# Three gathers in flight and one-hot blocks on GpSimd in a recommendation tower

### Which function is being tuned?

```python
e = jnp.stack([tbl_0[ids[:, 0]], tbl_1[ids[:, 1]], ..., tbl_39[ids[:, 39]]], axis=1)
...
xi = x[:, idx_i, :]
xj = x[:, idx_j, :]
t = jnp.einsum('bpe,pef->bpf', xi, W)
p = jnp.einsum('bpf,bpf->bp', t, xj)
h = p @ dense_w + dense_b
mu = jnp.mean(h, axis=-1, keepdims=True)
var = jnp.mean(jnp.square(h - mu), axis=-1, keepdims=True)
out = (h - mu) * jax.lax.rsqrt(var + LN_EPS) * gamma + beta
...
h = jnp.concatenate([z, dense_ctx], axis=1)
h = jnp.maximum(h @ W_top1 + b_top1, 0.0)
h = jnp.maximum(h @ W_top2 + b_top2, 0.0)
y = h @ W_top3
```

### What was edited?

A gather i waits for gather i - 3 instead of i - 1, up to i = 24; from 25 on it waits for its forerunner as before. The semaphores are now counted round by three instead of one for each group. After gathers 1, 3, 5, ... 23 GpSimd makes one of 12 one-hot blocks (letter L in MAKERS) with the same compare as VectorE; VectorE keeps 23 blocks and ScalarE 19. The transposes of a gathered group stand one duo earlier in VectorE's order, ahead of both halves of the duo. PICKED_BY and VECTOR_AT are set anew. The loads are as they were.

```diff
--- before.py
+++ after.py
@@ -37,8 +37,8 @@
 PICK_AT = [sum(PICK_V[:g]) for g in range(PG + 1)]
 V_MAX = max(PICK_V)
 BLOCKS = [(g, v) for g in range(PG) for v in range(PICK_V[g])]
-MAKERS = ("VVVAAVVV", "AVVVVVVA", "VAAVVVAV",
-          "VVVVVVAAVV", "AVVAVVVVVA", "AAAAAAAAAA")
+MAKERS = ("VLVAVVVA", "VVVVVLAV", "AVVAVVVL",
+          "VALVVVVVVL", "AAAAAAALLL", "ALLAAAALLA")
 
 TURNS = PER_CORE // 32
 
@@ -53,8 +53,8 @@
 DUOS = NP // 2
 FIRST = [min(n for n, p in enumerate(PAIRS) if s in p[1:]) // 2 for s in range(GROUPS)]
 
-PICKED_BY = [16, 27, 35, 42, 44, 44, 47, 47, 50, 50, 51, 54, 54, 54, 54, 54, 54, 54, 54, 54, 54, 54, 54, 54, 54]
-VECTOR_AT = [0, 0, 0, 0, 0, 0, 0, 0, 0, 0, 0, 0, 0, 0, 0, 0, 0, 1, 1, 1, 1, 1, 1, 1, 1, 2, 2, 2, 2, 2, 2, 3]
+PICKED_BY = [16, 29, 36, 36, 37, 37, 45, 46, 47, 49, 49, 54, 54, 54, 54, 54, 54, 54, 54, 54, 54, 54, 54, 54, 54]
+VECTOR_AT = [0, 0, 0, 0, 0, 0, 0, 0, 0, 0, 0, 0, 0, 0, 0, 0, 1, 1, 1, 1, 1, 1, 1]
 
 DIAG = ((((0, 0), (0, 1), (0, 2), (1, 3)), ((3, 0), (2, 1), (2, 2), (2, 3))),
         (((1, 0), (1, 1), (3, 2), (0, 3)), ((2, 0), (3, 1), (1, 2), (3, 3))))
@@ -66,6 +66,8 @@
 
 T_BANKS = 6
 U_RING = 8
+AHEAD = 3
+SPACED = 25
 HOT_RING = 10
 WIDE_RING = 4
 
@@ -91,6 +93,11 @@
 def turn(d, r):
 
     return SLOTS * d + r
+
+
+def landed(i, k):
+
+    return sum(m % AHEAD == k % AHEAD for m in range(i + 1))
 
 
 def half_at(n):
@@ -177,7 +184,7 @@
             return t_ps[:, M1 + m, 0, :]
 
         index_in, early_in = sem("index_in"), sem("early_in")
-        gathered = [sem(f"gathered{s}") for s in GATHER_S]
+        gathered = [sem(f"gathered{k}") for k in range(AHEAD)]
         table_in = [[sem(f"table_in{g}_{part}") for part in range(2)] for g in range(PG)]
         wide_in = [sem(f"wide_in{g}") for g in range(PG)]
         w_in = [sem(f"w_in{i}") for i in range(len(W_CUTS) - 1)]
@@ -185,6 +192,7 @@
         dense_in, y_out = sem("dense_in"), sem("y_out")
         index_ok, cols_ok, pick_ok = sem("index_ok"), sem("cols_ok"), sem("pick_ok")
         hot_dve, hot_square, hot_act, hot_used = sem("hot_dve"), sem("hot_square"), sem("hot_act"), sem("hot_used")
+        hot_pool = sem("hot_pool")
         warm_ok = sem("warm_ok")
         zeroed, eps_ok = sem("zeroed"), sem("eps_ok")
         t_ok, u_ok, summed = sem("t_ok"), sem("u_ok"), sem("summed")
@@ -212,20 +220,34 @@
 
         @block.gpsimd
         def _(pool):
+            def hots(g, v):
+                n = block_no(g, v)
+                pool.wait_ge(wide_in[g], 16)
+                if n >= HOT_RING:
+                    pool.wait_ge(hot_used, n - HOT_RING + 1)
+                nc.gpsimd.tensor_scalar(hot[:, n % HOT_RING, :], wide[:, g % WIDE_RING, :], row_of(g, v, 0), None,
+                                        ALU.is_equal).then_inc(hot_pool, 1)
+
+            mine = [b for b in BLOCKS if maker(*b) == "L"]
+            pool.wait_ge(early_in, 16)
             for j in range(GG):
 
                 if j < 2:
                     pool.wait_ge(index_ok, j + 1)
                 for n in range(TURNS):
-
-                    if n:
-                        pool.wait_ge(gathered[j], 16 * n)
-                    elif j:
-                        pool.wait_ge(gathered[j - 1], 16 * TURNS)
+                    i = TURNS * j + n
+
+                    ahead = AHEAD if i < SPACED else 1
+                    if i >= ahead:
+                        pool.wait_ge(gathered[(i - ahead) % AHEAD], 16 * landed(i - ahead, i - ahead))
                     pool.indirect_dma_start(
                         x_rows[:, j, n, :], None, table,
                         bass.IndirectOffsetOnAxis(ap=index[:, j, n:n + 1], axis=0),
-                    ).then_inc(gathered[j], 16)
+                    ).then_inc(gathered[i % AHEAD], 16)
+
+                    at, odd = divmod(TURNS * j + n - 1, 2)
+                    if odd == 0 and 0 <= at < len(mine):
+                        hots(*mine[at])
 
         @block.sync
         def _(sp):
@@ -360,7 +382,8 @@
 
             def cols(s):
                 j = GATHER_S.index(s)
-                dve.wait_ge(gathered[j], 16 * TURNS)
+                for k in range(AHEAD):
+                    dve.wait_ge(gathered[k], 16 * landed(TURNS * (j + 1) - 1, k))
                 nc.vector.transpose(x_cols[:, s, :], x_rows[:, j, :, :].rearrange("p n e -> p (n e)")).then_inc(cols_ok, 1)
 
             nc.vector.memset(hid1[:, 0, :], 0.0).then_inc(warm_ok, 1)
@@ -377,11 +400,10 @@
                 for at, b in zip(VECTOR_AT, [b for b in BLOCKS if maker(*b) == "V"]):
                     if at == d:
                         hots(*b)
+                for s in GATHER_S:
+                    if FIRST[s] == d + 2:
+                        cols(s)
                 multiply(d, 0)
-
-                for s in GATHER_S:
-                    if FIRST[s] == d + 1:
-                        cols(s)
                 multiply(d, 1)
 
             dve.wait_ge(consts_in, 16)
@@ -403,7 +425,7 @@
                 if v == 0 and g >= 2:
 
                     pe.wait_ge(pick_ok, g)
-                pe.wait_ge(hot_dve if maker(g, v) == "V" else hot_act, hots_made(g, v))
+                pe.wait_ge({"V": hot_dve, "A": hot_act, "L": hot_pool}[maker(g, v)], hots_made(g, v))
                 ring = block_no(g, v) % HOT_RING
                 for r in range(SLOTS):
                     last = nc.tensor.matmul(pick_ps(g)[r * EMB:(r + 1) * EMB, :], tables_sb[:, PICK_AT[g] + v, r * EMB:(r + 1) * EMB],
```

### Where does the old version spend its time?

The page is one execution under the profiler, slowest core; times in us unless marked ns, Lnnn a source line. Parts: engine busy times, 40 slices in busy tenths (PEclk is TensorE's granted clock), DMA queues, the critical chain, the costliest instruction groups (busy, mean ns, idle before and its releaser), DMA issues.

```text
span 155.7 us, 3370 instructions; the slowest of 8 cores (150.5 to 155.7 us)
## 1 busy us (share of the span) xinstructions
PE 108.5 (70%) x1488; PEld 59.2 (38%) x1488; DVE 83.9 (54%) x95; ACT 52.8 (34%) x59; POOL 31.0 (20%) x36
## 2 busy tenths in 40 slices
PE   6449978958992004999405999989910059999973
PEld 5224623524440003455103456534600034546771
DVE  2069949997530003878304779969920036994211
ACT  3069796969108999970000020000000000001120
POOL 0203011020202043223242424242242400000000
PEclk9965999996999555899985799999996555999999
DMA  3899999999999500000000000000000000000000
GB/s 49 198 282 337 225 242 325 236 267 177 210 256 392 206 13 4 8 8 4 13 4 8 4 13 4 8 8 8 8 4 8 4 4 0 4 0 6 0 0 0
DMA packets 5846, 13.83 MB, mean 89 GB/s; under 512 B 1480, under 2 KB 2632, under 8 KB 5576
## 3 DMA queue, kind: packets, MB, share of 16 engines
q1 hardware_dynamic: 4368, 12.55, 29.8%
q0 software_dynamic: 1024, 0.53, 2.6%
q10 hardware_dynamic: 440, 0.55, 1.6%
HBM read 13.62 MB, written 0.00 MB: 87 GB/s over the span
## 4 chain that ended last, share of the span: by engine, by line
DMA 73%; PE 16%; issue 7%; DVE 2%; POOL 1%; ACT 0%; POOLq 0%; DVEq 0%
DMA x_rows<-in_table,index 71%; PE h_ps L469 5%; PE t_ps L420 5%; PE t_ps L543 2%; DMA early_sb<-in_early 2%; PE t_ps L506 1%; POOL x_rows L225 1%; DVE hid L393 0%; PE t_ps L521 0%; PE t_ps L424 0%; DVE ln_rstd L389 0%; DVE hid L395 0%; DVE x_cols L364 0%; PE t_ps L514 0%; PE picked_ps L532 0%
## 5 line engine op out<-in xcount | busy, mean ns | idle before, releaser
L351 DVE TENSOR_TENSOR u<-t_ps,x_cols 128x1024 f32<-128x1024 f32 x50 | 58.2, 1213 | 16.3 <-PE t_ps L420 11.1
L420 PE MATMUL t_ps<-x_cols,w_sb 32*128 32x256 f32 x360 | 35.2, 458 | 35.1 <-issue 21.3
L225 POOL DMA_INDIRECT x_rows<-in_table,index x32 | 30.8, 963 | 93.2 <-DMA x_rows<-in_table,index 89.5
L420 PEld LDWEIGHTS t_ps<-x_cols,w_sb 32*128 32x128 f32 x360 | 22.0, 211 | 48.2 <-issue 30.4
L409 PE MATMUL picked_ps<-hot,tables_sb 128*32 128x256 f32 x368 | 25.4, 419 | 7.2 <-DVE hot L332 4.2
L275 ACT ACTIVATE hot<-wide,early_sb 128x1024 f32<-128x1024 int32 x22 | 25.0, 1137 | 14.3 <-PE picked_ps L409 7.7
L469 PE MATMUL h_ps<-u,dw 128*16 128x256 f32 x400 | 29.8, 416 | 0.0
L332 DVE TENSOR_SCALAR hot<-wide,early_sb 128x1024 f32<-128x1024 int32 x32 | 21.6, 745 | 5.6 <-DMA wide<-in_pick_ids 5.6
L278 ACT ACTIVATE hot<-hot 128x1024 f32<-128x1024 f32 x22 | 23.3, 1058 | 0.7
L364 DVE STREAM_TRANSPOSE x_cols<-x_rows 128x256 f32<-128x256 f32 x4 | 1.8, 445 | 34.8 <-DMA x_rows<-in_table,index 34.8
L409 PEld LDWEIGHTS picked_ps<-hot,tables_sb 128*32 128x32 f32 x368 | 12.5, 121 | 19.7 <-issue 11.2
(11 more groups left out here) (35 smaller groups left out, 20.0 us busy)
## 6 DMA issues: line engine op xcount, KB each, us to landing
wide<-in_pick_ids SPq DMA_DIRECT2D x6, 512.0 KB, 12.7
tables_sb<-in_pick_tables SPq DMA_DIRECT2D x6, 320.0 KB, 17.0
dw<-in_dense_w SPq DMA_DIRECT2D x4, 304.0 KB
w_sb<-in_w_pairs SPq DMA_DIRECT2D x1, 1216.0 KB, 26.6
tables_sb<-in_pick_tables SPq DMA_DIRECT2D x4, 256.0 KB, 11.5
w_sb<-in_w_pairs SPq DMA_DIRECT2D x1, 960.0 KB, 21.6
w_sb<-in_w_pairs SPq DMA_DIRECT2D x1, 704.0 KB, 16.2
consts_sb<-in_consts SPq DMA_DIRECT2D x1, 562.0 KB, 26.9
```

The lines of the kernel that those rows point to most:

```text
L225: pool.indirect_dma_start(x_rows[:, j, n, :], None, table, bass.IndirectOffsetOnAxis(ap=index[:, j, n:n + 1], axis=0),).then_inc(gathered[ ...
L351: nc.vector.tensor_tensor(u[:, n % U_RING], t_ps[:, bank:bank + 2], x.to_broadcast([128, 2, 2, PER_CORE]), ALU.mult).then_inc(u_ok, 1)
L420: return nc.tensor.matmul(t_ps[:, bank, k, :], w_sb[rows, at:at + ROW], x_cols[rows, a, :], start=True, stop=True)
```

### What were the times without the change?

| what | value |
| --- | --- |
| time, median of 3 runs | 156.76 us (156.74 to 157.28) |
| time of the profiled execution | 157.75 us |
| its span on the slowest core | 155.7 us (cores 150.5 to 155.7) |
| TensorE busy, matmuls | 108.5 us (70%) |
| VectorE busy | 83.9 us (54%) |
| ScalarE busy | 52.8 us (34%) |
| GpSimd busy | 31.0 us (20%) |
| chain that ended last: DMA of the gathers | 71% of the span |
| bytes moved by DMA | 13.83 MB |

### What happened to the run time?

The edit saved 12.8% of the run time.

The changed kernel takes 136.85 us (median of 4, 136.16 to 138.46) against 156.75 us before on the same chip: a ratio of 0.872, 95% interval 0.868 to 0.876, so 12.8% or 20 us less. The profiled execution took 136.93 us, and its slowest core's span is 135.1 us (cores 130.5 to 135.1). A ratio with an interval leaves out executions in which one die was disturbed; the other ratios compare medians of all executions.

A forecast was written before the change was run, and what follows sets the result against it. It took GpSimd's 32 one-at-a-time gathers as the bound. With three in flight: duo 4 near 48 us, duos 51, TensorE blocks about 5, ending 17.7, giving 122; clock and waits 5, span to time 1: 128 us, range 121 to 141.

The forecast's parts named there:

- the likeliest case of 128: Whole kernel: 122 us from the summed path, some 5 for clock and waits, 1 between span and time.
- gathers that share the loaded DMA engines by turns: Rival, gathers during loads: only seven land by 57 us, gathers end near 111; 141 us; no chance of its own given.
- The gathers set the end: GpSimd's string of 32 gathers, each issued after the former landed, bounds the kernel; last lands at 125.9 of 155.7 us.
- The 8.75 us under the loads are latency, not a share of bandwidth: Gathers of 16 KB during the big loads: with three under way, about three times as many land.
- The last seven gathers end around 80 to 90 us, ahead of need: End of the gather string: last seven stay one at a time, 18 us, yet end before duo 20 wants them.
- the rival that made the kernel slower: GpSimd needs 5 us per block of 1024 columns; gathers end near 137 us, time 168 us; slower given 0.05.
- dated the need by duo 20: Late duos: the last gathers are wanted only at duo 20, after they end around 80 to 90 us.
- VectorE saves 7 us on nine blocks fewer: VectorE's one-hot blocks: nine fewer at 0.745 us each, mostly early, offsetting a GpSimd block that comes late.
- VectorE and TensorE bind from duo 4 on: From duo 4, startable near 48 us: 21 duos take 51 us, remaining one-hot blocks on TensorE about 5.
- its 17.7: Kernel's end: what came after the last gather before the change, 29.8 us, less its five duos, 12.2 us.

The follow-up runs named there:

- the run with 14 gathers in a row: The kernel before with three gathers in flight to the end (SPACED = 32), blocks and order lists as before: 141.44 us, ratio 0.913.

### Why was the prediction right in its direction, and where it missed?

The time, 136.85 us, lies within the range of 121 to 141 us and 9 us above the likeliest case of 128. That the range still held it is partly luck: its upper end came from a rival, gathers that share the loaded DMA engines by turns, which did not happen. The main cause of the measured gain is that the gathers' latencies overlap. With three gathers in flight and nothing else changed, the kernel took 133.87 us where the kernel before took 158.68 on the same chip. With one gather in flight and everything else changed, it took 172.3 us there, slower than before.

**The gathers set the end: right.** Before, the last landed at 125.85 us, and each of the 32 but the first waited for its forerunner. Three in flight alone took 25 us off the time.

**The 8.75 us under the loads are latency, not a share of bandwidth: right.** Three gathers landed in the 7 to 10 us that one took. The changed kernel has issued 16 by 54 us, where the kernel before had issued 6. The first gathered group was transposed at 39.0 us and no longer held duo 4. The Trainium skill ("DMA: Bandwidth & Descriptors", the section on the anatomy of a GpSimd-issued DMA) puts most of a small transfer's time into a fixed part of about 2.0 us; the trace agrees after the loads, with 2.4 us for a gather of 16 KB, while under the loads it shows 8 us.

**The last seven gathers end around 80 to 90 us, ahead of need: missed.** They ended near 101 us. The term at fault is the price of GpSimd's one-hot blocks. The likeliest sum had no such term, and only the rival that made the kernel slower had one, 5 us a block, as a supposition. It measured 3.06 us a block, 36.7 us in all, in the very string that issues the gathers, so that a pair of gathers took 5.3 us after the loads instead of 2.5. With three gathers in flight and no blocks on GpSimd the last gather ended at 83.6 us, as forecast.

**Ahead of need, too, by the place of the transposes: missed.** The prediction dated the need by duo 20, which uses them. But VectorE works in order, and the change puts the last transposes in front of duo 18, so it waited there until 101.58 us. With the transposes put back to their old place, between the halves of duo 19, the kernel took 133.13 us, on another chip: a ratio of 0.841 instead of 0.872, or 4 to 5 us.

**VectorE saves 7 us on nine blocks fewer: missed.** It saved 1.2 us of busy time (21.6 to 20.4). While GpSimd works on blocks of its own, some of VectorE's take longer: six of the 23 took 1.5 to 1.6 us, each of them beside a block of GpSimd. The first 16 of them in the changed kernel:

```profile
9.65 14.09 DVE L354 TENSOR_SCALAR hot<-wide,early_sb 128x1024 f32<-128x1024 int32 x16 [5.94 <-DMA wide<-in_pick_ids]
```

That is 881 ns each; where GpSimd makes no blocks they took 747 ns. The Trainium skill ("SBUF — State Buffer", "SBUF: two separate sides") says that GpSimd and those operations of VectorE that need the pair of ports the two share lock it for a whole instruction. The trace agrees that they hold each other up, as GpSimd's blocks took 3.19 to 3.76 us beside VectorE's and 2.86 us later. It does not show a lock for a whole instruction: while GpSimd's first block ran, from 9.72 to 13.48 us, VectorE finished two of its own that had started meanwhile, in 1.61 and 0.74 us. How much of the end this set was not measured alone.

**VectorE and TensorE bind from duo 4 on: half right.** Up to 101.58 us the chain that ended last still runs in large part through GpSimd and the gathers; after that it is TensorE and VectorE. Duo 4 started at 50.7 us (48 forecast), and the last sums ended at 122.2 us, 71.5 us later. For that the sum had 51 for the multiplies, 5 for blocks on TensorE, 5 for the clock and waits, and 4.8 of its 17.7 for the end, as 12.9 us follow the last sums, before (142.8 to 155.7) as after (122.2 to 135.1). So it had 5.7 us too few here and 2.7 us too few up to duo 4. (The five duos inside the 17.7 are 12.1 us, not 12.2; the 17.7 is right.) Part of the excess shows in who waited for whom in the changed kernel (us in total, times, longest):

```profile
PE picked_ps L431 <- POOL hot L228: 10.9, 5, 3.6
```

TensorE waits 10.9 us for GpSimd's blocks, 4.0 of them after 50 us. To these come VectorE's idle 2.5 us ahead of duo 18 and a lowered clock behind it (0.66 in the stretch from 100 to 110 us, a mixture of its two levels); how the excess divides among these was not measured.

**What the GpSimd blocks are worth.** They aren't needed for the gain: on another chip, with blocks and transposes as before and three gathers in flight only up to number 19, the kernel took 124.84 us where the kernel before took 154.84, a ratio of 0.806. What they do is keep gathers apart. With three gathers in flight to number 24 and no blocks between, TensorE crawled on the cores of one die (9 to 39 matmuls from 59 to 66 us, where the other four cores did 113 to 128, with nothing in the profile that it waits for), and these took 128 us (median) where the others took 117. One gather at a time does the same spacing without 36.7 us of GpSimd's work. That comparison also has the order lists of before in it, so the blocks' own share is not separated from theirs.

### What carries over to other kernels?

When a small transfer waits on its forerunner, compare its time under load with its time alone: if it carries few bytes, put several in flight, and they land during the load, as 16 did here by 54 us instead of 6. Work added to the engine that issues them goes into the string of issues; here, after the loads, at its full price (2.87 of the 5.3 us for a pair of gathers). And an instruction that waits for late data should stand as late in an in-order engine as its first user allows; a duo and a half too early cost 4 to 5 us here.

### What did the runs show of the hardware that was not expected?

Gathers issued 1.2 us apart by GpSimd, in a longer row and after the loads, slow TensorE down on the cores of one die: with 14 in a row, 5 to 24 matmuls in 5 us where a core of the other die does 76 to 91, with nothing in the profile that it waits for. VectorE falls idle with it, while ScalarE works on (4.93 of 5 us). Then the granted clock falls to 0.50, the lower of its two levels. The slower die's cores end 11 us after the other's with 7 gathers in a row and, on another chip, 20 us after with 14. On the first chip it was cores 4 to 7, on the other cores 0 to 3, each time in every execution of the kernel. Pairs of gathers with a 2.9 us block behind them (dies at 132.0 and 132.2 us), or one gather at a time (119.6 and 117.8 us), don't do it.

Why the TensorE of one die crawls, and not that of the other, stays open. One candidate is that it gets its instructions late: the Trainium skill ("Runtime: NRT & Kernel Launch", "Instruction fetch mechanics") says that an engine's instructions come in blocks by DMA, which it calls mostly hidden. The trace speaks against late blocks. On core 0 of the run with 14 gathers in a row, the last two packets of instructions before the crawl moved at 52.5 and 53.3 us and took 0.93 and 0.49 us. From 55 to 75 us the gathers' queue is the only one with packets (398 of them). The crawl lasts from about 55 to 70.5 us and ends 2.3 us after the last gather was issued, without a new packet of instructions.
